# Holding GpSimd's first add of a head until VectorE has negated the maxima of the next one

### What is the reference?

```python
scores = jnp.einsum('bnesd,bntd->bnest', q, k) * d ** 0.5 + causal
att = jax.nn.softmax(scores, axis=-1)
qkv = jnp.einsum('bnest,bntd->bnesd', att, v)
```

### What does the change do?

GpSimd waits, ahead of the first of the three adds of head n - 2, for the semaphore that VectorE raises when it has negated the maxima of head n - 1. No instruction that computes is added, removed or resized.

```diff
                 for n in range(NH):
-                    ending = Head(bt, n - 2)
+                    begun, ending = Head(bt, n - 1), Head(bt, n - 2)
                     for u in range(UNITS):
                         if ending.real() and u < ADDS:
+                            if u == 0 and begun.real():
+                                pool.wait_ge(S["minus_max"], begun.g + 1)
                             add(ending, T + u)
```

### What does the profiler show before the change?

One profiled execution on the slowest core, in us unless ns is written; L12 is line 12 of the kernel. 1 busy time (PEld: TensorE's weight loads), 2 busy tenths in 40 slices (PEclk: granted clock), 3 DMA queues, 4 the chain that ended last, 5 costly groups with the idle time before them and its releaser, 6 DMA issues.

```text
span 1257.4 us, 22193 instructions
## 1 busy us (share of the span) xinstructions
PE 1107.9 (88%) x7590; PEld 607.5 (48%) x7590; DVE 974.0 (77%) x2573; ACT 643.3 (51%) x1249; POOL 691.9 (55%) x615
## 2 busy tenths in 40 slices
PE   5787886789999999999999999999999999999842
PEld 3554554344555545454555454545455545555421
DVE  5997995556878787878787878888888878787542
ACT  4777885245455554545544545454545454545410
POOL 4676775023555565656555564656565655555653
PEclk8998998689999999999999999999999999999965
DMA  6323341657373746364646565655546374643000
GB/s 192 126 85 116 95 109 21 97 78 103 55 105 61 97 61 94 61 94 60 95 72 89 75 91 76 94 73 82 84 72 94 61 108 62 95 65 48 11 9 8
DMA packets 74528, 99.74 MB, mean 79 GB/s; under 512 B 8240, under 2 KB 35280, under 8 KB 74416
## 3 DMA queue, kind: packets, MB, share of 16 engines
q1 hardware_dynamic: 74416, 98.32, 47.8%
HBM read 21.36 MB, written 4.19 MB: 20 GB/s over the span
## 4 chain that ended last, share of the span: by engine, by line
PE 53%; DVE 23%; DMA 10%; POOL 5%; issue 5%; ACT 2%; SPq 1%; POOLq 0%; DVEq 0%; ACTq 0%
PE b_p L1226 10%; PE b_out L1263 9%; PE b_p L1243 7%; PE b_sum L1276 6%; DVE b_p L945 6%; DMA QS_low<-mrow 5%; DMA QS_high<-q 4%; PE b_tail L1364 3%; PE b_p L1246 3%; PE b_hp L613 2%; PE b_tail L1214 2%; PE b_p L1231 2%; DVE e L368 2%; DVE fx L1027 2%; DVE s_row_max L950 2%
## 5 line engine op out<-in xcount | busy, mean ns | idle before, releaser
L945 DVE CUSTOM_DVE_ANT_0 b_p<-b_p,causal 128x512 f32<-128x512 f32 (+1 forms) x512 | 316.7, 634 | 122.1 <-PE b_p L1226 121.9
L899 POOL TENSOR_TENSOR s_prob<-s_prob,s_prob_j 128x512 f32<-128x512 f32 x192 | 254.5, 1348 | 211.1 <-PE b_out L1263 205.9
L1204 ACT ACTIVATE s_prob_j<-b_p 128x512 f32<-128x512 f32 x384 | 219.8, 595 | 164.7 <-PE b_p L1243 110.5
L1204 ACT ACTIVATE s_prob<-b_p 128x512 f32<-128x512 f32 x256 | 152.5, 597 | 242.7 <-PE b_p L1243 144.2
L1226 PE MATMUL b_p<-KS,QS_low 96*128 96x256 f32 (+3 forms) x512 | 175.7, 401 | 21.8 <-DVE s_row_max L945 17.6
L1226 PE MATMUL b_p<-KS,QS_high 96*128 96x256 f32 (+3 forms) x512 | 157.4, 364 | 0.8
L950 DVE TENSOR_REDUCE s_row_max<-b_p 128x2 f32<-128x512 f32 (+1 forms) x192 | 132.0, 687 | 33.6 <-PE b_p L1231 32.7
L1226 PEld LDWEIGHTS b_p<-KS,QS_low 96*128 96x128 f32 x512 | 89.9, 196 | 134.3 <-DVE s_row_max L945 52.2
L1243 PE MATMUL b_p<-QS_low,KS 98*128 98x512 f32 x320 | 141.0, 441 | 10.5 <-DMA QS_low<-mrow 10.5
L1243 PE MATMUL b_p<-QS_high,KS 98*128 98x512 f32 x320 | 142.2, 446 | 1.9 <-ACT s_prob_j L1204 1.4
L1226 PEld LDWEIGHTS b_p<-KS,QS_high 96*128 96x128 f32 x512 | 88.3, 190 | 81.1 <-DVE s_row_max L950 26.8
(11 more groups left out here) (170 smaller groups left out, 2082.9 us busy)
## 6 DMA issues: line engine op xcount, KB each, us to landing
QS_low<-q SPq DMA_DIRECT2D x96, 256.0 KB, 5.6
QS_high<-q SPq DMA_DIRECT2D x96, 256.0 KB, 6.7
adj<-in_adj SPq DMA_DIRECT2D x16, 1024.0 KB, 5.4
KS<-s SPq DMA_DIRECT2D x48, 256.0 KB, 5.6
live<-live SPq DMA_DIRECT2D x64, 128.0 KB, 8.6
x_all<-in_x SPq DMA_DIRECT2D x16, 256.0 KB, 5.7
out<-fo SPq DMA_DIRECT2D x16, 256.0 KB, 5.2
QS_low<-mrow SPq DMA_DIRECT2D x32, 16.0 KB
```

What stands on the lines that cost most here:

```text
L899: nc.gpsimd.tensor_tensor(to, to, prob_j[:, v - T], ALU.add).then_inc(S["added"], 1)
L945: nc.vector.tensor_tensor_reduce(out=src, in0=src, in1=k["causal"][:, N - width:N], scale=1.0, scalar=-3e38, op0=ALU.add, op1=ALU.max, acc ...
L1204: nc.scalar.activation(prob(h, v).rearrange("p e q -> p (e q)"), b_p2[:, v % 2], ACT.Exp, scale=SCALE).then_inc(S["p2_exp"], 1)
```

### What were the times without the change?

| | before |
|---|---|
| median of 3 runs | 1260.26 us (1255.68 to 1261.3) |
| the profiled execution's own time | 1259.14 us |
| its span | 1257.4 us |
| TensorE busy | 1107.9 us (88%) |
| VectorE busy | 974.0 us (77%) |
| ScalarE busy | 643.3 us (51%) |
| GpSimd busy | 691.9 us (55%) |
| chain that ended last | TensorE 53%, VectorE 23%, DMA 10%, GpSimd 5%, issue 5% |

### Did it help?

The edit hardly moved the run time (-0.32%).

The changed kernel took 1257.01 us in the median of 22 runs (1253.96 to 1261.41), the kernel before 1261.06 us in the median of 22 runs (1255.68 to 1266.74). The ratio is 0.9968 with a 95% interval of 0.9955 to 0.998, so it is 2.5 to 5.7 us faster. I had forecast 13 us.

What follows compares the result with a forecast made beforehand. Heads were taken as bound by a chain through TensorE, VectorE and one DMA. 14 to 15 boundaries at 0.85 us each gave 13 us, so 1260.3 - 13 = 1247 us, range 1240 to 1259 us.

Steps and rivals of the forecast that it cites:

- That GpSimd's add stalls VectorE's second negation, once per batch, and that the change ends it.: Boundary after each batch's first head: negation takes 1.23 us behind an add, median 176 ns; change ends it 1.05 us earlier.
- That the 1.05 us saved on VectorE shorten the path by 0.85 us.: TensorE's transpose of the maxima at that boundary: 0.85 us gained each, part lost to adds ending 0.3 us later.
- The 11.3 us in 14 places that I took as support: TensorE's transpose of the maxima waiting behind the second negation: 11.3 us in 14 places, about one boundary per batch.
- That there are 14 to 15 such boundaries.: Boundaries after each batch's first head: 14 to 15 of them, times 1.05 us, sum to 15 us before losses.
- That what is gained passes through the DMA of the queries to the end.: Chain after the transpose: an earlier transpose pulls forward TensorE, the queries' transfer issue and its landing, once per batch.
- That nothing else moves much.: Rest of the kernel: the change adds no work; other boundaries have their adds later than the negation anyway.
- the way I had named by which the moved adds could cost time: Moved adds meet longer two-operand VectorE instructions, delayed sums hold ScalarE's exponentials: 0.5 us net loss per batch, 1268 us; slower 0.06.

### Why was the prediction wrong in size?

**That GpSimd's add stalls VectorE's second negation, once per batch, and that the change ends it.** This was right. The negation took 1.23 us in 13 batches before, with an add that had begun 0.1 us earlier, and at most 0.18 us in all 64 heads after. It was 1.22 us in 13 batches again where the new wait stood at the other three heads only. It has two tensors in SBUF as inputs. The SBUF page of the Trainium skill ("SBUF — State Buffer", section "Who interferes with whom") says that a VectorE instruction with two SBUF inputs and a GpSimd instruction that reads SBUF exclude each other for a whole instruction, and that the one that began first wins. The traces agree: of the three adds that begin at 772.84 us and take 3.75 us, the first must end at about 774.09 us, and the negation ended at 774.16 us.

**That the 1.05 us saved on VectorE shorten the path by 0.85 us.** This step failed, and it is the largest error. I had taken 0.2 us off for GpSimd's later adds, and nothing for work that TensorE has queued. At that boundary TensorE has four score matmuls ahead of the transpose of the maxima, and had been idle only for the rest. From the first of them to the transpose it took 1.61 us before and 1.05 us after, so 0.56 us were on the path and 0.49 us were hidden behind TensorE's own work. The second head, from negation to negation, went from 13.36 to 12.79 us in 13 batches, 7.4 us in all, where I had put 13 us. With a further 0.35 us of work put on VectorE ahead of the freed negation, the transpose did not come later, and the kernel took 1254.65 us beside 1256.4 us with the change alone. The trace had a number nearer to it: TensorE's own idle time was 0.41 us at such a place (the bracket of the transpose's row), 5.3 us in 13 places. The 11.3 us in 14 places that I took as support was the idle time of the weight load, which runs beside the matmul before it.

**That there are 14 to 15 such boundaries.** It was 13; a small error.

**That what is gained passes through the DMA of the queries to the end.** By and large this was right. With TensorE kept busy by three unused matmuls in each of its two long pauses, so that the clock stayed up there, the kernel with the change took 1255.06 us and the one without it 1261.52 us. Of the 7.4 us gained in the second heads, 6.4 us were left over the four heads of 13 batches.

**That nothing else moves much.** Two small things did. At the boundary of the first head the adds begin 0.04 us later, and an instruction on VectorE that also stands behind an add, the centring, went from 1522 to 1556 ns; with the new wait at the second head alone it stayed at 1522 ns. That is a mild form of the way I had named by which the moved adds could cost time. And TensorE's clock: in the single profiled executions the changed kernel had six stretches of 3.4 us at half clock between 300 and 1190 us and the kernel before two, at 1.6 us each, which hides the gain in that pair (spans 1256.6 and 1257.4 us). Over many runs the difference is small: mean granted clock 0.9478 in 34 runs of the change and 0.9495 in 56 runs before, about one such stretch. The prediction had no term for the clock.

**The main cause of the measured outcome**, 4 us faster (ratio 0.9968, 0.9955 to 0.998), is that VectorE's second negation no longer stands behind GpSimd's add, on the path of the maxima at the start of each batch's second head, and it is worth 0.57 us there, 7.4 us in all. With the new wait at that boundary alone the kernel took 1256.01 us beside 1261.99 us before (ratio 0.9951, 0.9933 to 0.9968), and with the wait at the other three alone 1264.85 us beside 1261.73 us (0.9985 to 1.0042). From 7.4 us, about 1 us goes in the first and third heads. The rest of the way to the measured 4 us lies in the clock, some 1.2 to 2 us on the mean, and in the scatter of the runs: a repetition gave 5.3 us (0.9928 to 0.998), and two lines fitted to time and clock of 56 runs before and 34 after are 6.7 us apart at an equal clock. That the change itself makes the clock fall more often is not shown; the kernel with the wait at the second head alone had 0.9497.

### What carries over to other kernels?

A small VectorE instruction with two SBUF inputs beside a long GpSimd instruction costs what is left of the long one; look in its line for a maximum far above the median (here 1228 against 176 ns), and start the GpSimd work behind it. What that is worth is not the stall (1.05 us here), but at most what the next engine on the chain really lost by it: count the work that stands queued ahead of its waiting instruction. Of its idle times the matmul row's (0.41 us) was nearer to what was gained (0.56 us) than the weight load's (0.84 us), and somewhat low. Before two profiled executions are compared in a sum, compare their granted clocks by stretches, because a few stretches at half clock can hide a gain of some us.

### What did the runs show of the hardware?

- TensorE's granted clock fell to 0.50 for 3.42 us after a pause of only about 1 us, in one place after an idle time of 0.45 us. In the window ahead of one fall the engine had been busy 1.11 of 2 us, and 7.86 of the 8 us before that. Most pauses of about that length brought no fall (of TensorE's 20 idle times of 0.7 to 1.1 us between 320 and 1170 us a fall followed two before and four after the change), and the batches in which one came differed from trace to trace. With three matmuls of 128x512 in each pause the clock stayed at 1.00 from 320 to 1190 us, in both kernels.
- The time scatters with the clock. In one series of 27 runs the kernel before lay between 0.942 and 0.954 in mean clock and between 1257.9 and 1271.57 us in time, and over 56 runs it lost 0.85 us for each 0.001 of mean clock.
- The contention is of whole instructions: the second negation was 0.17 to 0.18 us or 1.22 to 1.23 us, and nothing between, in the trace before. The centring, of 128x512, took 0.69 us at its shortest and 1.52 to 1.57 us behind an add.
